# A two-layer kernel's first loads, one order around its middle and its last block rearranged

## The edit

The first loads: fillers go from 3 before and 2 inside each of the third and fourth loads' products to 7 before the third's alone; the loads 8 and 9 come and are split in halves; a pair product starts with its passes on high weights, waiting on those alone; and the two small loads move from behind load 11 to behind load 14. The orders: the split of the hidden block 0 goes ahead of load 11, `expansion` behind `h_low 1`, and `x1_high` of block 0 ahead of the high part of load 36. The last block: the residual of its last 256 columns is split by ScalarE and GpSimd and added by TensorE with an identity, and the two halves are scaled and stored by two engines.

```diff
-FILLERS = ((0, 0), (0, 0), (3, 2), (3, 2))
+FILLERS = (0, 0, 7, 0)
...
+HALVED = (8, 9)
-SMALL_AFTER = 11
+SMALL_AFTER = 14
 ACT_ORDER
-    ("high", 8), ("silu", 0), ("high", 9), ("high", 10), ("high", 11),
-    ("h_high", 0), ("silu", 1), ("high", 12), ("high", 13), ("term_high", 0), ("high", 14), ("h_high", 1),
+    ("high", 8), ("silu", 0), ("high", 9), ("high", 10), ("h_high", 0),
+    ("high", 11), ("silu", 1), ("high", 12), ("high", 13), ("high", 14), ("h_high", 1), ("term_high", 0),
...
-    ("high", 32), ("high", 33), ("high", 34), ("high", 35), ("high", 36), ("x1_high", 0, 0), ("x1_high", 0, 1),
+    ("high", 32), ("high", 33), ("high", 34), ("high", 35), ("x1_high", 0, 0), ("x1_high", 0, 1), ("high", 36),
...
-    ("silu", 10), ("high", 47), ("h_high", 9), ("high", 48), ("h_high", 10), ("normalise_first",)
+    ("silu", 10), ("high", 47), ("h_high", 9), ("high", 48), ("h_high", 10), ("sum_high",), ("normalise_first",), ("scale_last",)
 DVE_ORDER
-    ("low", 7), ("low", 8), ("low", 9), ("product", 0), ("low", 10), ("low", 11), ("h_low", 0),
-    ("low", 12), ("product", 1), ("expansion",), ("low", 13), ("low", 14), ("h_low", 1), ("term_low", 0), ("term", 1),
+    ("low", 7), ("low", 8), ("low", 9), ("product", 0), ("low", 10), ("h_low", 0), ("low", 11),
+    ("low", 12), ("product", 1), ("low", 13), ("low", 14), ("h_low", 1), ("expansion",), ("term_low", 0), ("term", 1),
...
-    ("add_end", 2, 1), ("sums_end", 2, 1), ("mean_variance", 2, 1), ("normalise", 2, 1)
+    ("sums_last",), ("mean_variance", 2, 1), ("shift_last",), ("normalise_last",)
 SyncE
+                if n in HALVED:
+                    sp.dma_start(staged_at(n)[:, 0:H], src[:, 0:H]).then_inc(half_staged[HALVED.index(n)], 16)
+                    sp.dma_start(staged_at(n)[:, H:PLACE], src[:, H:PLACE]).then_inc(staged[n % STAGE], 16)
...
-            sp.dma_start(out_t[LAST_M], res[:, LAST_M, :]).then_inc(stored, 16)
+            sp.dma_start(out_t[LAST_M][:, 0:HC], res[:, LAST_M, 0:HC]).then_inc(stored, 16)
 GpSimd
+                if n == MS:
+                    pool.wait_ge(sum_hi, 1)
+                    nc.gpsimd.tensor_tensor(last_sum[:, LO, :], res[:, LAST_M, HC:H], last_sum[:, HI, :].bitcast(f32),
+                                            ALU.subtract).then_inc(sum_ready, 1)
 ScalarE
+            def sum_high():
+
+                nc.scalar.activation(ident_high[:, :], ident[:, :], ACT.Copy)
+                act.wait_ge(acc_read, ADDS.index((2, LAST_M)) + 1)
+                nc.scalar.activation(last_sum[:, HI, :], res[:, LAST_M, HC:H], ACT.Copy).then_inc(sum_hi, 1)
+
+            def scale_last():
+
+                cols = res[:, LAST_M, HC:H]
+                act.wait_ge(last_shifted, 1)
+                act.wait_ge(rstd_made, 2 * MS)
+                nc.scalar.activation(cols, cols, ACT.Copy, scale=rstd[:, LAST_M:MS]).then_inc(scaled, 1)
+                act.wait_ge(scaled, 2)
+                act.dma_start(out_t[LAST_M][:, HC:H], cols).then_inc(stored, 16)
 VectorE
+            def sums_last():
+
+                half = COL_HALVES - 1
+                dve.wait_ge(down_done, LAST_DOWN[2, LAST_M] + 1)
+                nc.vector.bn_stats(stats[:, LAST_M, 6 * half:6 * half + 6], end_bank(2, half)).then_inc(end_stats_made, 1)
+
+            def shift_last():
+
+                cols = res[:, LAST_M, HC:H]
+                dve.wait_ge(mv_made, 2 * MS)
+                nc.vector.tensor_scalar(cols, end_bank(2, COL_HALVES - 1), meanvar[:, LAST_M, 0:1], None, ALU.subtract)\
+                  .then_inc(last_shifted, 1)
+
+            def normalise_last():
+
+                cols = res[:, LAST_M, 0:HC]
+                dve.wait_ge(rstd_made, 2 * MS)
+                nc.vector.tensor_scalar(cols, cols, meanvar[:, LAST_M, 0:1], rstd[:, LAST_M:MS],
+                                        ALU.subtract, ALU.mult).then_inc(normed, 1)
 TensorE, expansion_products
-                        if passes[0] != LAST_PASS:
-                            keep_warm(FILLERS[k][passes[0] != FIRST_PASS])
                         if passes[0] == FIRST_PASS:
+                            keep_warm(FILLERS[k])
 TensorE, pair_product
-                    split_wait((side, layer, j))
                     dst = banks(u, slice(c * CT, (c + 1) * CT))
-                    for k in range(KC):
-                        for a, b in HALVES:
...
+                    for passes in (HALVES[:2], HALVES[2:]):
+                        if passes[0] == FIRST_PASS:
+                            high_wait((side, layer, j))
+                        else:
+                            split_wait((side, layer, j))
+                        for k in range(KC):
+                            for a, b in passes:
 TensorE, end
+                    if ends and layer == 2 and half == COL_HALVES - 1:
+                        pe.wait_ge(sum_ready, 1)
+                        for b in (HI, LO):
+                            nc.tensor.matmul(end_bank(layer, half), ident_high[:, :], last_sum[:, b, :],
+                                             start=False, stop=False)
```

More of the change, by code:

```diff
@@ L261, in two_layer_kernel @@
         meanvar = sb("meanvar", [P, MS, 2])
+        last_sum = sb("last_sum", [P, 2, HC], f32r)
+        ident_high = sb("ident_high", [P, P], f32r)
         rstd = sb("rstd", [P, MS])
@@ L283, in two_layer_kernel @@
         x_lo = sem("x_lo")
+        half_staged = [sem(f"half_staged{n}") for n in HALVED]
+        half_hi = sem("half_hi")
+        half_lo = sem("half_lo")
         split_hi = sem("split_hi")
@@ L314, in two_layer_kernel @@
         scaled = sem("scaled")
+        last_shifted = sem("last_shifted")
+        sum_hi = sem("sum_hi")
+        sum_ready = sem("sum_ready")
         rstd_made = sem("rstd_made")
@@ L397, in _ @@
                     .rearrange("(p c) -> p c", p=P)
-                sp.dma_start(staged_at(n), src).then_inc(staged[n % STAGE], 16)
+                if n in HALVED:
+                    sp.dma_start(staged_at(n)[:, 0:H], src[:, 0:H]).then_inc(half_staged[HALVED.index(n)], 16)
+                    sp.dma_start(staged_at(n)[:, H:PLACE], src[:, H:PLACE]).then_inc(staged[n % STAGE], 16)
+                else:
+                    sp.dma_start(staged_at(n), src).then_inc(staged[n % STAGE], 16)
                 if n == SMALL_AFTER:
@@ L407, in _ @@
             sp.wait_ge(normed, MS + 1)
-            sp.dma_start(out_t[LAST_M], res[:, LAST_M, :]).then_inc(stored, 16)
-            sp.wait_ge(stored, 16 * MS)
+            sp.dma_start(out_t[LAST_M][:, 0:HC], res[:, LAST_M, 0:HC]).then_inc(stored, 16)
+            sp.wait_ge(stored, 16 * (MS + 1))
         @block.gpsimd
@@ L444, in high @@
                 load = LOADS[n]
+                if n in HALVED:
+                    act.wait_ge(half_staged[HALVED.index(n)], 16)
+                    nc.scalar.activation(split_at(load, HI)[:, 0:H], staged_at(n)[:, 0:H], ACT.Copy)\
+                      .then_inc(half_hi, 1)
+                    act.wait_ge(staged[n % STAGE], 16 * (n // STAGE + 1))
+                    nc.scalar.activation(split_at(load, HI)[:, H:PLACE], staged_at(n)[:, H:PLACE], ACT.Copy)\
+                      .then_inc(split_hi, 1)
+                    return
                 if n in MERGES:
@@ L527, in normalise_first @@
                 nc.scalar.activation(rows, rows, ACT.Copy, scale=rstd[:, 0:1]).then_inc(scaled, 1)
+            def sum_high():
[9 more added lines that the diff above has]
+                act.dma_start(out_t[LAST_M][:, HC:H], cols).then_inc(stored, 16)
             parts = {"high": high, "term_high": term_high, "silu": silu, "h_high": h_high,
-                     "x1_high": x1_high, "narrow_high": narrow_high, "normalise_first": normalise_first}
+                     "x1_high": x1_high, "narrow_high": narrow_high, "normalise_first": normalise_first, "scale_last": scale_last,
+                     "sum_high": sum_high}
             for part, *what in ACT_ORDER:
@@ L540, in low @@
                         dve.wait_ge(high, n + 1)
+                        nc.vector.tensor_tensor(split_at(load, LO)[:, cols], staged_at(n)[:, cols],
+                                                split_at(load, HI)[:, cols].bitcast(f32), ALU.subtract)\
+                          .then_inc(made, 1)
+                    return
+                if n in HALVED:
+                    halves = ((slice(0, H), half_hi, HALVED.index(n) + 1, half_lo), (slice(H, PLACE), split_hi, n + 1, split_done))
+                    for cols, high, count, made in halves:
+                        dve.wait_ge(high, count)
                         nc.vector.tensor_tensor(split_at(load, LO)[:, cols], staged_at(n)[:, cols],
@@ L692, in _ @@
                      "last_rank": last_rank, "merge": merge, "add": add, "sums": sums, "add_end": add_end,
-                     "sums_end": sums_end, "mean_variance": mean_variance, "normalise": normalise}
+                     "sums_end": sums_end, "mean_variance": mean_variance, "normalise": normalise,
```

(27 more changed lines are left out.)

## The program it belongs to

```python
# layer 1
up, delta = x @ up_w.T, x @ gate_w.T - local_point       # 128 columns each
terms = sum over 7 terms of (power of delta * up) @ weight_i.T
x = layernorm(x + terms + (silu(x @ gate.T) * (x @ up.T)) @ down.T)
# layer 2, each of gate, up and down with a rank-16 correction
x = layernorm(x + (silu(x @ gate.T) * (x @ up.T)) @ down.T)
```

## Where the time went without the edit

| what | value |
|---|---|
| profiled execution, its own time | 124.47 us |
| its span, slowest core | 122.7 us |
| TensorE matmuls, busy share | 114.7 us, 93% |
| VectorE, ScalarE, busy share | 72%, 52% |
| span by the chain of waits: PE, DMA, DVE | 84%, 5%, 3% |
| granted clock, mean of each core | 0.986 to 0.996 |
| `rstd` power on GpSimd, 128x1, x4 | mean 767 ns |
| out store, 256 KB | median 2.0 us from issue to landing |

### One profiled run, no edit

One profiled execution on the slowest core, in us unless ns is written; L12 is line 12 of the kernel. 1 busy time (PEld: TensorE's weight loads), 2 busy tenths in 40 slices (PEclk: granted clock), 3 DMA queues, 4 the chain that ended last, 5 costly groups with the idle time before them and its releaser, 6 DMA issues.

```text
span 122.7 us, 2421 instructions; the slowest of 8 cores (121.5 to 122.7 us)
## 1 busy us (share of the span) xinstructions
PE 114.7 (93%) x730; PEld 101.8 (83%) x730; DVE 88.4 (72%) x129; ACT 64.1 (52%) x96; POOL 7.5 (6%) x20
## 2 busy tenths in 40 slices
PE   6987999999999999999998999999999999999920
PEld 2566999999899899888896898899989898998820
DVE  1425677579999999979769999999920673346661
ACT  4437748649788898197250739486310252322040
POOL 4000005300000000000401000000000000000020
PEclk9999999999999999999999999999999999999998
DMA  2988969999999976997985289995000000000012
GB/s 44 232 239 307 353 192 352 346 331 345 313 323 345 318 215 160 322 336 177 251 281 166 24 290 268 244 341 216 0 0 0 0 5 0 0 0 0 0 63 108
DMA packets 7915, 23.02 MB, mean 188 GB/s; under 512 B 1120, under 2 KB 1120, under 8 KB 7904
## 3 DMA queue, kind: packets, MB, share of 16 engines
q1 hardware_dynamic: 7904, 22.88, 59.7%
HBM read 22.35 MB, written 0.52 MB: 186 GB/s over the span
## 4 chain that ended last, share of the span: by engine, by line
PE 84%; DMA 5%; DVE 3%; issue 2%; ACT 1%; SPq 1%; POOLq 0%; DVEq 0%; ACTq 0%
PE sides L755 39%; PE acc L855 28%; PE sides L781 9%; DMA stage<-in_first 5%; PE sides L855 2%; PE short L838 1%; PE sides L759 1%; PE short L801 1%; SPq L398 1%; PE short L831 1%; PE sides L790 1%; DVE res L657 1%; DVE stats L665 1%; DVE W L555 1%; ACT xs L461 1%
## 5 line engine op out<-in xcount | busy, mean ns | idle before, releaser
L755 PE MATMUL sides<-xs,W 128*128 128x256 f32 x396 | 50.2, 283 | 0.2 <-DVE W L555 0.2
L755 PEld LDWEIGHTS sides<-xs,W 128*128 128x128 f32 x396 | 49.1, 191 | 1.0 <-issue 0.4
L555 DVE TENSOR_TENSOR W<-stage,W 128x1024 fp32r<-128x1024 f32 (+1 forms) x39 | 42.2, 1111 | 7.3 <-ACT W L464 6.6
L464 ACT ACTIVATE W<-stage 128x1024 fp32r<-128x1024 f32 (+1 forms) x39 | 36.8, 965 | 16.0 <-DVE stage L638 8.5
L855 PE MATMUL acc<-W,hs 128*128 128x512 f32 x111 | 26.8, 391 | 0.0
L855 PEld LDWEIGHTS acc<-W,hs 128*128 128x128 f32 x111 | 20.5, 188 | 4.0
L590 DVE TENSOR_TENSOR h<-sides,h 128x512 f32<-128x512 f32 (+1 forms) x11 | 7.3, 661 | 8.5 <-PE sides L759 8.4
L781 PE MATMUL sides<-W,xs 128*128 128x512 f32 x48 | 11.8, 394 | 0.4 <-DVE xs L610 0.4
L498 ACT ACTIVATE hs<-h 128x512 fp32r<-128x512 f32 (+1 forms) x9 | 5.4, 602 | 11.8 <-DVE h L590 11.6
L781 PEld LDWEIGHTS sides<-W,xs 128*128 128x128 f32 x48 | 8.8, 188 | 2.6 <-issue 0.8
L855 PE MATMUL acc<-W,ts 128*128 128x512 f32 x39 | 9.2, 389 | 0.0
(11 more groups left out here) (78 smaller groups left out, 84.4 us busy)
## 6 DMA issues: line engine op xcount, KB each, us to landing
stage<-in_stream SPq DMA_DIRECT2D x31, 512.0 KB, 7.7
stage<-in_stream SPq DMA_DIRECT2D x8, 256.0 KB, 6.7
stage<-in_stream SPq DMA_DIRECT2D x4, 352.0 KB, 4.7
stage<-in_first SPq DMA_DIRECT2D x4, 256.0 KB, 4.1
stage<-in_stream SPq DMA_DIRECT2D x2, 480.0 KB, 5.4
res<-in_x_rows SPq DMA_DIRECT2D x1, 512.0 KB, 7.8
out<-res SPq DMA_DIRECT2D x2, 256.0 KB, 2.0
lp<-in_local_point SPq DMA_DIRECT2D x1, 0.5 KB, 8.5
```

The source lines that it names most:

```text
L464: nc.scalar.activation(split_at(load, HI), staged_at(n), ACT.Copy).then_inc(split_hi, 1)
L555: nc.vector.tensor_tensor(split_at(load, LO), staged_at(n), split_at(load, HI).bitcast(f32), ALU.subtract).then_inc(split_done, 1)
L755: mm = nc.tensor.matmul(dst, weights, xs[:, b, k, 0:CT], start=(k == 0 and (a, b) == FIRST_PASS), stop=(layer == 1 and k == KC - 1 and (a, ...
```

## Expected

TensorE was taken to bound the kernel nearly throughout, matmuls busy for 93% of the span. Terms of -0.6, -0.4 and -0.3 us summed to -1.3 us; with a part perhaps lost again, 125.5 us was expected, range 124.5 to 126.9.

## On the chip

The kernel now needs 0.73% more time.

The time went up: 126.71 us median (125.63 to 129.18, 20 runs) against 125.95 us (20 runs) of the kernel before on the same chips, a ratio of 1.0073 (95% interval 1.0044 to 1.0102), about 0.92 us. I had forecast 1.0% faster. In some executions the cores of one die take over 1% longer than those of the other, or the whole time is over 1.5% above the fastest; ratios, and means over executions, leave these out.

What follows compares the result with a forecast made beforehand.

Steps and rivals of the forecast that it cites:

- Start: First pair product: waiting on ScalarE's high part alone, without 0.40 us of fillers, it starts near 10.64, not 11.28: -0.6 us.
- Middle: Transposed rows copied before load 36 on ScalarE: TensorE's 0.44 us idle time for them goes, -0.4 us.
- End: Last block: VectorE's addition leaves, TensorE ends later, two engines scale, stores are smaller: -0.3 us in all.
- The scaling and the missing addition: Last block: 0.42 us addition leaves VectorE; scaling 256 columns on each of two engines saves about 0.2 us.
- TensorE's end: Last block: after copy and subtraction, five matmuls of 0.12 us end near 117.9, about 0.4 us later, eating the addition.
- A part may be lost again where a shifted TensorE meets a load or VectorE.: Caveat on the -1.3 us sum, no place or separate size given; with it the time is near 125.5 us.
- The strongest way to the other side: Fourth load's products idle TensorE over 1 us, clock halves; end subtraction over 1 us: 128.2 us; over 1% slower, chance 0.09.

## Looking back

### Why the prediction was wrong

The forecast was 125.5 us, 1% faster, as a sum of -0.6 us at the start, -0.4 us in the middle and -0.3 us at the end. The kernel became 0.73% slower, 0.92 us. **The main cause is a term that the sum did not have: TensorE's longer program costs 0.67 us outside the span**, where the span of a core runs from its first to its last instruction. The time stands, on average, 2.42 us above the slowest core's span in the changed kernel and 1.75 us in the kernel before. The added waits of the pair products and of the tail lift TensorE's program from 1,710 to 1,742 instructions, and a seventh 16 KB packet of code comes 1.7 to 1.8 us behind the span on all 8 cores.

With 29 of those waits taken out (and the passes behind them in the old order), the seventh packet is gone and the time stands 1.50 to 1.59 us above the span in each of 13 runs. Neither edit does it by itself: the kernel before with the new last block (1,715 instructions) stands at 1.60 us, with the new start (1,737) at 1.68, both with six packets. Against the two kernels with the new last block and six packets the price is 0.8 to 0.9 us; 0.67 is what it comes to against the kernel before. With both halves of the last block stored by SyncE, and the changed kernel otherwise, the slowest core's span averaged 123.15 us against 123.13 before on the same chip and the time stood 2.37 against 1.75 us above it: there the whole loss, 1.0043 (1.0000 to 1.0086), lay outside the span. That the excess goes with TensorE's program is shown; that the fetch itself is what delays the end is an inference, as no run made the program longer and left all else alone.

The Trainium skill, Runtime: NRT & Kernel Launch, section Instruction fetch mechanics, says that code is fetched in 16 KiB blocks of 256 instructions through a DMA queue of its own, and that crossing a block is mostly hidden. The traces agree on the block in these packets, 16,384 bytes (the packets of code in another queue have 8,192), and on the hiding in mid-kernel: the stretch from the first hidden block's product to the first term's, with two of them, took 28.25 us on 14 of 16 cores, whether a packet took 0.9 or 2.15 us. At the end the crossing was not hidden, and the measurement decides.

Inside the span the kernel lost another 0.27 us on average over the cores, by one trace of each kernel: -0.48 at the start, +0.41 ahead of the transposes, +0.36 at the end and -0.02 elsewhere. With the 0.67 us that is 0.94, near the 0.92 measured, and part of that nearness is luck, as one trace of each is a small sample (below). Of the 2.2 us between -1.3 and +0.92 the missing term is 0.67, the end 0.66, the stretch ahead of the transposes 0.41, the middle 0.4 and the start 0.12: without the 0.67 us the kernel would still have been about 0.25 us slower, and not 1.3 us faster.

Point by point:

- *Start, -0.6 us: the first gate and up products wait for the high weights alone.* Right in kind, and near in size: in these two traces the first hidden block's product starts 0.48 us earlier on average. In them it came from another place than I read: the first pair product starts no earlier (10.86 and 10.82 us); in the kernel before, TensorE lost 0.3 to 1.0 us on five of eight cores inside the 96 matmuls behind it (12.0 us on average, now 11.5). Over more traces both places gain. In five with the new start (40 cores) the first pair product starts at 10.40 us on average and the hidden block's product at 22.05; in three with the old start (24 cores) at 10.92 and 22.93. That is 0.9 us, 0.5 of it where I had forecast 0.6. Single cores begin the pair products anywhere between 9.5 and 12.0 us, so no single core shows this wait.
- *Middle, -0.4 us: the transposed rows are copied ahead of load 36.* The mechanism exists on one core. In the kernel before TensorE took 2.58 us from the transposes to the next product on core 0 and 1.97 to 1.99 us on the other seven; now it takes 1.97 to 2.06 us everywhere. On average nothing was to be had.
- *End, -0.3 us: TensorE adds the residual, two engines scale.* Mis-sized, and it turned the sign: +0.36 us on average. The scaling and the missing addition gave 0.65 us, as summed (0.62). TensorE's end came 1.04 us later, not 0.4: from the end of the residual sum (116.87) to the first identity product (118.42) it took 1.55 us, where I had 1.2; the subtraction took 0.74 us and not 0.6, and each hand-over between engines 0.10 to 0.15 us; the five matmuls took 0.8 us, not 0.6. With the new last block alone a core's span was 0.31 us longer on average, while the time above the span was 0.15 us shorter: 1.0018 (0.9984 to 1.0052) of the time before.
- *"A part may be lost again where a shifted TensorE meets a load or VectorE."* It was, and more than the part gained on some cores: +0.41 us on average, up to +1.6 us, from the terms to the transposes. VectorE is nearly full from load 15 to load 29, and it finished the low part of load 29 on average 5.5 us after the terms began. The transposes come 11.27 us after that beginning, or 4.27 us after that low part, whichever is later, so beyond 7.0 us VectorE holds them. In the changed kernel it is 7.04 us, up to 8.6. TensorE is 0.5 us earlier and VectorE 1.0 us later, and two moves stand behind that. The small loads, now behind load 14, let load 15 land 2.3 to 6.2 us behind load 14 (1.4 to 1.9 us before), and in the new orders its high part waits on ScalarE behind the later expansion product. With both moves in place 9 of 24 cores passed 11.5 us (three traces), with neither 1 of 32 (four traces). With the new orders alone, and the small loads back behind load 11, it was 4 of 16 (two traces, one of a long execution); with the small loads moved alone 1 of 8 (one long execution). So either can do it, and these few cores do not show which weighs more. The loads 8 and 9 in halves do not: with them in place and neither move all 8 cores took 11.27 us. The small loads moved alone gave 1.0024 (0.9991 to 1.0057), no clear loss.
- *The strongest way to the other side*, a halved clock for want of fillers, did not happen: TensorE was granted 1.00, the upper level of 2.4 GHz, in every stretch from 4.5 to 24 us of cores 0 and 4, though the fillers moved.

The start by itself shows how a gain is given back: alone, with the transposes 0.8 us earlier than in kernels with the old start on the same chip, it measured 0.9999 (0.9963 to 1.0034). Its last store of 256 KB took 2.9 us to land and not 2.0, with an 8 KB packet of code in the same microseconds. That the packet is what delays the store is an inference from 24 of 24 cores that have both, in the three kernels with the new start and the old last block; no run moved it by itself. TensorE's waits do not place it: with 29 of them taken out of the changed kernel it stayed 1.1 to 1.5 us behind the span. It moves with the number of VectorE's instructions instead (316 in the kernels where it meets the store, 310, 312 or 314 in the others), which was not tested by itself.

What stays open: why the small loads hold up the one behind them by 2 us on some cores and 6 us on others, and what in the 4 us behind the span the seventh packet delays.

### What to carry to other kernels

A wait read on the slowest core is not a wait of the kernel: look at the same stretch on all cores before it enters the sum, and ask of the engine next in line how much room it has when the first one gets faster. Count instructions as well: where more waits make TensorE's program need one more block of code, the fetch can fall behind the span, and its price here, 0.67 us, is as large as what such edits win. Look for packets of code in the last store too: here the two came together, and the store took 0.9 us longer. Compare the time less the slowest core's span in both kernels; a difference there is in none of the instructions that the span counts.

### What was not expected of the hardware

- Code packets of 16 KB (0.9 to 2.2 us each) cost nothing seen in mid-kernel, but with the one behind the span the time stood 2.42 us above the slowest core's span on average, in the kernel before 1.75 us, and 1.50 to 1.59 us in each of 13 runs once 29 TensorE waits, and the packet, were gone.
- A store from ScalarE's queue beside SyncE's, in the kernel before, cost nothing measurable: 0.9975 (0.9939 to 1.0010), time less span 1.74 us.
- Two loads of 0.5 and 3 KB, 128 packets each, let the 512 KB load behind them land up to 6 us after its forerunner, and up to 7 us in other executions. DMA view of the changed kernel, core 0, from 20 to 30 us:

```profile
DMA  9799668998987756657756767969948999889989
GB/s 410 311 328 197 262 229 279 426 313 328 331 297 264 295 213 279 263 230 312 247 213 246 262 262 214 312 262 312 344 164 279 377 344 344 262 328 393 344 344 377
DMA packets 1095, 2.95 MB, mean 295 GB/s; under 512 B 377, under 2 KB 377, under 8 KB 1094
```

The small packets lie between 22 and 27 us, most of them before 25, and the rate is mostly below 300 GB/s between 23 and 27 us. The Trainium skill, DMA: Bandwidth & Descriptors, section Why small descriptors are slow (HBM only), tells of a fixed cost for each packet. The small packets themselves took 9 ns each, so the trace does not show by that cost alone where 2 to 6 us go.
